# A decoder layer on 8 cores: outer taps of the first 127 tokens moved to GpSimd, convolution pairs and instruction order replanned

## The chip, the cores and the metric

One Trainium2 chip, eight cores, one launch. Every core computes one batch element on its own; nothing passes between the cores. The metric is device time in microseconds of the slowest core, lower is better.

## What is computed

For each core, `x` is 512 tokens by 256 features. Three sub-layers follow one another, each with a layer norm ahead and the input added behind (cut from the reference):

```python
x = x + attention(layernorm(x), Wq, Wk, Wv, Wo)     # 16 heads, scores squared, causal, divided by their sum
x = x + mix(layernorm(x), ctx)                      # (gelu(h @ ctx.T) * (h @ ctx.T)) @ ctx
x = x + ffn(layernorm(x), w1, conv_w, conv_b, w2)

def ffn(x, w1, conv_w, conv_b, w2):                 # d_model 256, d_hidden 1024
    h = bit_linear(x, w1)                           # rows of x rounded to 8 bits, weights to -1, 0, 1
    h = depthwise_conv1d(h, conv_w) + conv_b        # three taps along the tokens, per hidden channel
    return bit_linear(silu(h), w2)                  # again rounded to 8 bits per token
```

The second rounding needs, for each token, the largest magnitude over all 1024 hidden channels, so a token's down projection starts only when all its channels are through the silu.

## The kernel before

Tokens are cut into four tiles of 128. The hidden channels lie on the partitions in eight blocks `f` of 128, taken two at a time as four pairs `i`. Because a tap needs its neighbour token, the part behind the convolution is cut into four windows `w`: tokens 0 to 126, 127 to 254, 255 to 382 and 383 to 511. Tile `t` of the down projection uses window 1, 2, 3, 3.

Every engine has one in-order list of instructions, written out by hand at the end of its block; semaphores are all that ties the lists together. `ffn_up` (TensorE) and `up_scaled` (VectorE) write the hidden rows `hs`. The convolution of a window and pair then goes one of two ways, chosen by `PE_PAIRS`:

- On TensorE, `convolve` multiplies by three diagonal matrices (`diags`, built by GpSimd in `tap_diagonal`) and sums in PSUM; `silu_of_product` on ScalarE reads PSUM and adds the bias.
- On the other engines, `centre_tap` (ScalarE) makes the middle tap plus bias, `left_taps` and `right_taps` (VectorE, one instruction for each block) add the outer ones in place, and `silu` (ScalarE) follows.

Then `magnitudes` (ScalarE) takes absolute values into `hs`, `fold_pair`, `fold_to_one`, `max_of_last_pair` and `fold_last` (VectorE) take maxima over the blocks, `hidden_max_rows` (TensorE) turns them to tokens, `token_max`, `token_clip`, `token_inverse` (VectorE) make the scale, `spread_hidden_scales` and `s2B_copy` spread it, `scale_hidden` (VectorE) applies it, `round_hidden` rounds (two instructions on ScalarE for the pairs in `ROUNDED_ON_ACT`, one on VectorE for the others), `ffn_down` (TensorE) multiplies, `finish` (VectorE) adds the residual, and the rows are stored. GpSimd has, besides, the causal `mask`, and `rstd`, which takes the power -0.5 of a tile's variance.

Before, 9 of the 16 pairs are on TensorE (none of window 0, three of window 1, two of window 2, four of window 3). The other seven are 14 blocks, 28 instructions of VectorE.

Of the kernel before, what the change touches and what calls it, by code (L numbers as in the profile page):

```python
# [5 lines left out]
def decoder_layer(nc, x, ctx_rows, ctx_cols, w_qk, w_v, w_o, w_up, conv_w, conv_b, w_down, out):  # L6
# [9 lines left out]
    ALU = mybir.AluOpType  # L16
# [5 lines left out]
    P = 128  # L22
# [30 lines left out]
    PE_PAIRS = ((), (1, 2, 3), (0, 1), (0, 1, 2, 3))  # L53
    ROUNDED_ON_ACT = [(0, 0), (0, 2), (1, 0), (1, 1), (1, 2), (2, 1), (2, 3), (3, 1)]
    DIAG_BLOCKS = sorted({2 * i + n for pairs in PE_PAIRS for i in pairs for n in range(2)})

    with ExitStack() as stack:
# [6 lines left out]
        def each(name, count=T):  # L64
# [67 lines left out]
        am = sb("am", [P, L])  # L132
        mx4, mq4 = sb("mx4", [P, WINDOWS, 2]), sb("mq4", [P, WINDOWS, 2])
# [45 lines left out]
            sem("centre_ready"), sem("left_ready"), sem("conv_ready"), sem("silu_ready"))  # L179
        diag_ready, conv_in_psum = sem("diag_ready"), sem("conv_in_psum")  # L180
# [38 lines left out]
        def tapped(w, f):  # L219
            return TAPPED.index((w, f)) + 1  # L220

# [53 lines left out]
        def _(pool):  # L275
# [18 lines left out]

            def tap_diagonal(f, tap):
# [36 lines left out]
            tap_diagonal(0, 1)  # L332
            tap_diagonal(0, 2)
            tap_diagonal(1, 0)
            tap_diagonal(1, 1)
            tap_diagonal(1, 2)
# [4 lines left out]
            rstd(1, 0)  # L341
# [3 lines left out]
            mask(2, 0)  # L345
            mask(2, 1)
# [4 lines left out]
            tap_diagonal(5, 2)  # L351
            tap_diagonal(6, 0)
            tap_diagonal(6, 1)
            tap_diagonal(6, 2)
            rstd(1, 1)
# [3 lines left out]
            mask(3, 0)  # L359
            rstd(2, 0)  # L360
            mask(3, 1)
            rstd(2, 1)
            rstd(1, 2)
            rstd(1, 3)
            rstd(2, 2)
            rstd(2, 3)
# [3 lines left out]
        def _(act):  # L370
# [1094 lines left out]
```

## Time and profile before

| | us |
|---|---|
| three runs, median | 96.61 |
| lowest, highest | 96.35, 98.65 |
| the profiled execution, its own time | 96.0 |
| its span on the slowest core (core 4) | 94.2 |
| spans of all cores | 93.0 to 94.2 |

The span runs from the first to the last instruction of a core; 1.8 us of the profiled execution's time lie outside it. All rows of the trace below are core 4's. A row gives the start, the time taken and the engine; a group of a few instructions of one line is one row with its count.

### The profile page before, as it was taken

The page shows a single profiled execution, that of the slowest core. Times are in us where ns is not written, and L with a number is a line of the kernel's source. Part 1 is how long each engine was busy: PE and PEld are TensorE (multiplying, and loading weights), DVE is VectorE, ACT ScalarE, POOL GpSimd, SP SyncE. Part 2 cuts the span into 40 slices and gives each one's busy share as a digit, 9 for nine tenths or more (in the row PEclk, how much of TensorE's full clock was granted, in tenths as well). Part 3 has the DMA queues.
Part 4 walks back from the last instruction along what each step waited for, and adds up shares of the span by engine and source line. Part 5 has one row for each costly group of instructions (what it writes and reads, how often), then busy time and mean ns, then how long its engine had stood idle before and what let it go on. Part 6 is the DMA issues. An engine that isn't in the chain of part 4 may idle for free.

```text
span 94.2 us, 2597 instructions; the slowest of 8 cores (93.0 to 94.2 us)
## 1 busy us (share of the span) xinstructions
PE 85.6 (91%) x971; PEld 72.8 (77%) x971; DVE 69.1 (73%) x210; ACT 68.8 (73%) x153; POOL 30.2 (32%) x59
## 2 busy tenths in 40 slices
PE   4975799999998999999999999998999999958980
PEld 4955598798976797798777979887798999934650
DVE  2507509399927079948328999999999999999870
ACT  6242494677757677578697869999998999979700
POOL 6626344099998963084002200023001000000000
PEclk9999999999999999999999999999999999998599
DMA  1598899960000000000000000000000000000033
GB/s 52 142 241 202 309 360 220 292 199 0 7 0 0 3 7 0 0 10 3 0 0 0 7 0 0 7 0 0 0 7 0 0 3 0 0 0 0 7 111 111
DMA packets 4684, 5.42 MB, mean 58 GB/s; under 512 B 576, under 2 KB 4160, under 8 KB 4672
## 3 DMA queue, kind: packets, MB, share of 16 engines
q1 hardware_dynamic: 4672, 5.26, 19.0%
q8 instruction: 8, 0.13, 0.6%
q14 instruction: 4, 0.03, 0.1%
HBM read 4.73 MB, written 0.52 MB: 56 GB/s over the span
## 4 chain that ended last, share of the span: by engine, by line
PE 59%; ACT 18%; DVE 10%; issue 6%; DMA 3%; POOL 1%; SPq 1%; DVEq 0%; POOLq 0%
PE psum L1127 23%; PE psum L1178 12%; PE psum L1195 6%; PE psum L1240 6%; PE psum L1302 5%; ACT act_out L470 5%; DMA wqk_raw<-w_qk 3%; PE psum L1132 2%; ACT act_out L507 2%; ACT hs L496 2%; PE psum L1204 2%; ACT act_out L476 2%; DVE hs L832 2%; DVE act_out L904 2%; POOL wqk L286 1%
## 5 line engine op out<-in xcount | busy, mean ns | idle before, releaser
L428 ACT ACTIVATE A<-psum 128x1024 f32<-128x1024 f32 x20 | 19.6, 1022 | 7.8 <-PE psum L1178 7.3
L280 POOL TENSOR_TENSOR rs<-ve,neg_half 128x1 f32<-128x1 f32 x12 | 6.8, 568 | 27.1 <-DVE ve L663 27.1
L292 POOL TENSOR_SCALAR_AFFINE_SELECT A<-A 128x1024 f32<-128x1024 f32 x8 | 10.2, 1283 | 10.6 <-ACT A L428 10.6
L1127 PE MATMUL psum<-hs,diags 128*128 128x128 f32 (+1 forms) x108 | 13.5, 277 | 0.0
L1127 PEld LDWEIGHTS psum<-hs,diags 128*128 128x128 f32 x108 | 12.6, 192 | 0.4 <-issue 0.3
L1178 PE MATMUL psum<-qT,kT 32*128 32x256 f32 x160 | 11.5, 400 | 0.5 <-ACT qT L392 0.5
L1127 PE MATMUL psum<-xn1T,wqk 128*128 128x128 f32 x64 | 8.4, 280 | 1.6 <-POOL wqk L286 1.1
L299 POOL TENSOR_TENSOR diags<-ident,cw 128x128 f32<-128x128 f32 x24 | 9.7, 435 | 0.0
L1195 PE MATMUL psum<-A,V 128*32 128x128 f32 x320 | 9.6, 274 | 0.0
L1178 PEld LDWEIGHTS psum<-qT,kT 32*128 32x128 f32 x160 | 7.3, 184 | 2.8 <-issue 1.7
L1127 PEld LDWEIGHTS psum<-xn1T,wqk 128*128 128x128 f32 x64 | 7.8, 191 | 2.1 <-issue 1.3
L1195 PEld LDWEIGHTS psum<-A,V 128*32 128x32 f32 x320 | 8.5, 110 | 0.7 <-issue 0.3
L1127 PE MATMUL psum<-xn2T,ctxT 128*128 128x128 f32 x64 | 8.2, 278 | 0.5 <-ACT xn2T L445 0.5
L1127 PEld LDWEIGHTS psum<-xn2T,ctxT 128*128 128x128 f32 x64 | 7.6, 192 | 0.8 <-ACT xn2T L445 0.6
L1240 PE MATMUL psum<-ctxR,gT 128*128 128x256 f32 x32 | 8.1, 387 | 0.0
L1240 PEld LDWEIGHTS psum<-ctxR,gT 128*128 128x128 f32 x32 | 5.6, 190 | 1.2 <-issue 0.6
L470 ACT ACTIVATE act_out<-hs,cb,cw 128x127 f32<-128x127 f32 (+1 forms) x14 | 6.2, 484 | 0.4 <-DVE hs L832 0.3
L904 DVE TENSOR_TENSOR act_out<-act_out,s2B 128x256 f32<-128x256 f32 (+2 forms) x16 | 6.2, 422 | 0.3 <-ACT s2B L515 0.3
L507 ACT ACTIVATE act_out<-psum,cb 128x128 f32<-128x128 f32 (+1 forms) x18 | 5.6, 363 | 0.8 <-PE psum L1127 0.7
L1302 PE MATMUL psum<-w_dn_q,hq 128*128 128x256 bf16 x32 | 5.6, 343 | 0.4 <-ACT hq L485 0.4
L496 ACT ACTIVATE hs<-act_out 128x256 f32<-128x256 f32 (+2 forms) x15 | 5.7, 414 | 0.1
L832 DVE TENSOR_TENSOR hs<-psum,sB 128x512 f32<-128x512 f32 x8 | 5.4, 686 | 0.0
(104 smaller groups left out, 166.2 us busy)
## 6 DMA issues: line engine op xcount, KB each, us to landing
act_out<-w_up SPq DMA_DIRECT2D x1, 1024.0 KB, 8.7
act_out<-w_down SPq DMA_DIRECT2D x1, 1024.0 KB, 14.2
x_in<-x SPq DMA_DIRECT2D x4, 128.0 KB, 4.2
wqk_raw<-w_qk SPq DMA_DIRECT2D x4, 128.0 KB, 3.5
ctxT<-ctx_cols SPq DMA_DIRECT2D x1, 512.0 KB, 9.8
ctxR<-ctx_rows SPq DMA_DIRECT2D x1, 512.0 KB, 12.0
out<-xn SPq DMA_DIRECT2D x4, 128.0 KB, 2.1
wv<-w_v SPq DMA_DIRECT2D x1, 256.0 KB, 5.5
```

Of the source, the lines that this page charges most:

```text
L292: pool.affine_select(out=own, in_=own, compare_op=ALU.is_ge, fill=0.0, base=0, pattern=[[0, SIDE], [1, P]], channel_multiplier=-1).then_in ...
L299: pool.tensor_tensor(diag(f, tap), ident[:, :], cw[:, f, tap:tap + 1].to_broadcast([P, P]), ALU.mult).then_inc(diag_ready, 1)
L428: act.activation(A[:, group(t, side) % RING, j, :], psum[:, 2 * buf:2 * buf + 2, :].rearrange("p a n -> p (a n)"), ACT.Square, scale=QSCAL ...
L470: act.activation(cv[:, f, a:b], hs[:, f, a + 1:b + 1], ACT.Identity, scale=cw[:, f, 1:2], bias=cb[:, f:f + 1]).then_inc(centre_ready, 1)
L496: act.activation(parts(w, 2 * i, 2), act_out[:, 2 * i:2 * i + 2, a:b], ACT.Abs).then_inc(abs_ready[w], 1)
L507: ins = act.activation(act_out[:, f, a:b], psum[:, bank, n * HALF:n * HALF + b - a], ACT.Silu, bias=cb[:, f:f + 1])
L904: dve.tensor_tensor(act_out[:, 2 * i:2 * i + 2, a:b], act_out[:, 2 * i:2 * i + 2, a:b], s2B[:, a:b].unsqueeze(1).to_broadcast([P, 2, b - a ...
L1127: ins = pe.matmul(dst, lhsT, rhs, start=(n == 0), stop=(n == len(pairs) - 1))
L1178: ins = pe.matmul(psum[:, bank + r, m * 2 * P:(m + 1) * 2 * P], kT[row:row + ROWS, j, m, :], qT[row:row + ROWS, t, m, :, :].rearrange("p e ...
L1195: ins = pe.matmul(psum[32 * a:32 * a + 32, bank, g * P:(g + 1) * P], V1[:, j, GROUP * g + a, :], A[:, slot, j, at:at + P], start=(j == 0), ...
L1240: ins = pe.matmul(psum[:, bank, 0:D], gT[:, t % 2, c, :], ctxR[:, c, :], start=(c == 0), stop=(c == NC - 1))
L1302: ins = pe.matmul(psum[:, bank, 0:D], hq[:, f, t * P:(t + 1) * P], w_dn_q[:, f, :], start=(f == 0), stop=(f == NF - 1))
```

## The change

- `PE_PAIRS` becomes none, two, four and four: ten pairs on TensorE. Window 1 keeps pairs 2 and 3 on ScalarE and VectorE, window 0 all four.
- The outer taps of window 0 go to GpSimd. It has no instruction in use here that multiplies and adds, so `tap_product` writes a product of both blocks of a pair into `side_taps` and `tap_sum` adds it to the centre tap: four instructions of 128x2x127 for each pair, 16 in all, each sum waiting for the instruction ahead of it.
- `ROUNDED_ON_ACT` grows from eight pairs to ten; `s2B_copy` of windows 2 and 3 moves from ScalarE to VectorE, and other small copies change engine.
- All five lists, and the PSUM banks, are in a new order. On ScalarE all four `gelu` pairs stand ahead of the first `silu`, and its list has two table loads where it had four.

```diff
-    PE_PAIRS = ((), (1, 2, 3), (0, 1), (0, 1, 2, 3))
-    ROUNDED_ON_ACT = [(0, 0), (0, 2), (1, 0), (1, 1), (1, 2), (2, 1), (2, 3), (3, 1)]
+    PE_PAIRS = ((), (0, 1), (0, 1, 2, 3), (0, 1, 2, 3))
+    ROUNDED_ON_ACT = [(0, 0), (0, 1), (0, 3), (1, 0), (1, 1), (1, 2), (2, 1), (2, 2), (3, 0), (3, 2)]
+    POOL_TAPS = [(0, 0), (0, 1), (0, 2), (0, 3)]
...
+            def tap_product(w, i, tap):
+
+                a, b = WINDOW[w]
+                f, done = 2 * i, POOL_TAPS.index((w, i))
+                if tap == 0:
+                    pool.wait_ge(conv_loaded, 32)
+                    pool.wait_ge(centre_ready, tapped(w, f + 1))
+                    pool.wait_ge(hs_ready, 2 * LAST_TILE[w] + f // (NF // 2) + 1)
+                if done:
+                    pool.wait_ge(pool_conv_ready, done)
+                pool.tensor_tensor(side_taps[:, tap // 2, :, 0:b - a], hs[:, f:f + 2, a + tap:b + tap],
+                                   cw[:, f:f + 2, tap:tap + 1].to_broadcast([P, 2, b - a]),
+                                   ALU.mult).then_inc(side_tap_ready, 1)
+
+            def tap_sum(w, i, tap):
+
+                a, b = WINDOW[w]
+                f, done = 2 * i, POOL_TAPS.index((w, i))
+                pool.wait_ge(side_tap_ready, 3 * done + 1 + tap)
+                pool.tensor_tensor(cv[:, f:f + 2, a:b], cv[:, f:f + 2, a:b], side_taps[:, tap // 2, :, 0:b - a],
+                                   ALU.add).then_inc(side_tap_ready if tap == 0 else pool_conv_ready, 1)
...
             def silu(w, i):
                 a, b = WINDOW[w]
-                act.wait_ge(conv_ready, tapped(w, 2 * i + 1))
+                if (w, i) in POOL_TAPS:
+                    act.wait_ge(pool_conv_ready, POOL_TAPS.index((w, i)) + 1)
+                else:
+                    act.wait_ge(conv_ready, on_vector(w, 2 * i + 1))
```

The new order is seen at three places. First GpSimd's list, its end. Before, behind the last diagonals (L299) stand only masks (L292) and powers (L280):

```order
L299 TENSOR_TENSOR diags<-ident,cw 128x128 x3
L292 AFFINE_SELECT A<-A 128x1024 [waits squared]
L280 TENSOR_TENSOR rs<-ve,neg_half 128x1 [waits consts_ready,var2_ready]
L292 AFFINE_SELECT A<-A 128x1024 [waits squared]
L280 TENSOR_TENSOR rs<-ve,neg_half 128x1 [waits consts_ready,var2_ready]
L280 TENSOR_TENSOR rs<-ve,neg_half 128x1 [waits consts_ready,var1_ready] x2
L280 TENSOR_TENSOR rs<-ve,neg_half 128x1 [waits consts_ready,var2_ready] x2
```

Now the products (L311) and sums (L320) follow; the power of tile 2 of the third norm stands behind the fifth of them, and the power of tile 3, the last row below, behind all sixteen:

```order
L286 TENSOR_TENSOR rs<-ve,neg_half 128x1 [waits consts_ready,var1_ready]
L311 TENSOR_TENSOR side_taps<-hs,cw 128x2x127 [waits hs_ready,centre_ready,conv_loaded]
L311 TENSOR_TENSOR side_taps<-hs,cw 128x2x127
L320 TENSOR_TENSOR act_out<-act_out,side_taps 128x2x127 [waits side_tap_ready] x2
L311 TENSOR_TENSOR side_taps<-hs,cw 128x2x127 [waits hs_ready,pool_conv_ready,centre_ready,conv_loaded]
L286 TENSOR_TENSOR rs<-ve,neg_half 128x1 [waits consts_ready,var2_ready]
L311 TENSOR_TENSOR side_taps<-hs,cw 128x2x127 [waits pool_conv_ready]
...
L320 TENSOR_TENSOR act_out<-act_out,side_taps 128x2x127 [waits side_tap_ready] x2
L286 TENSOR_TENSOR rs<-ve,neg_half 128x1 [waits consts_ready,var2_ready]
```

Second, VectorE's list around `up_scaled` of tile 2 (L832 before, two in a row). Before, the row quantisation of tile 3 and the folds of window 1 (L856) stand ahead of it:

```order
L856 TENSOR_TENSOR hs<-hs 128x2x128 [waits abs_ready1]
L800 TENSOR_SCALAR mq<-mx,rs 128x1 [waits rstd2_ready,row_max_ready]
L805 RECIPROCAL sc<-mq 128x1 [waits row_max_clipped]
L810 TENSOR_SCALAR sdq<-mq,wmean 128x1 [waits wmean_ready,row_max_clipped]
L815 TENSOR_SCALAR rsc<-sc,rs 128x1 [waits row_inverse_ready]
L856 TENSOR_TENSOR hs<-hs 128x2x128 [waits folded1,abs_ready1]
L820 TENSOR_SCALAR xn<-xn,rsc 128x256 [waits row_scale_ready]
L832 TENSOR_TENSOR hs<-psum,sB 128x4x128 [waits xqT_ready,up_in_psum] x2
```

Now six of the eight remaining tap instructions (L885 left, L892 right) stand between `add_mix` of tile 3 (L838) and `up_scaled` of tile 2 (L876, the row with x2):

```order
L876 TENSOR_TENSOR hs<-psum,sB 128x4x128 [waits xqT_ready,up_in_psum]
L838 TENSOR_TENSOR x<-psum,x 128x256 [waits mix_in_psum]
L885 SCALAR_TENSOR_TENSOR act_out<-hs,cw,act_out 128x128 [waits centre_ready] x2
L699 BN_STATS st<-x 128x6 [waits x2_ready]
L892 SCALAR_TENSOR_TENSOR act_out<-hs,cw,act_out 128x128 [waits left_ready] x2
L885 SCALAR_TENSOR_TENSOR act_out<-hs,cw,act_out 128x128 [waits centre_ready] x2
L876 TENSOR_TENSOR hs<-psum,sB 128x4x128 [waits xqT_ready,up_in_psum] x2
```

Those six now wait for ScalarE's centre taps of window 1 and run on VectorE after the mix of tile 3 has been added.

Third, TensorE's list around `context_down` of tile 3 (L1240 before, L1275 after, four matmuls of the program). Before, one convolution pair (L1127 with `diags`, six matmuls) stands ahead of it, and eight behind:

```order
L1127 MATMUL psum<-hs,diags 128x128 x6
L1132 MATMUL psum<-ident,xn 128x128 x2
L1127 MATMUL psum<-xqT,w_up_q 128x128 x8
L1127 MATMUL psum<-xn2T,ctxT 128x128 x8
L1283 MATMUL psum<-ident,am 128x128
L1240 MATMUL psum<-ctxR,gT 128x256 x4
```

Now none stands ahead of it, and all ten stand behind, with the four `ffn_up` of tiles 2 and 3 between them:

```order
L1275 MATMUL psum<-ctxR,gT 128x256 x4
L1287 MATMUL psum<-identb,xq 128x128 x2
L1288 MATMUL psum<-ident,sdq 128x128
L1162 MATMUL psum<-hs,diags 128x128 x6
L1162 MATMUL psum<-xqT,w_up_q 128x128 x16
L1162 MATMUL psum<-hs,diags 128x128 x24
```

The mix of tile 3 is now the point where TensorE changes over from attention and mix to the convolutions.

## Rows read from the trace of the kernel before

**Rows 1.** The page, parts 1 and 4: busy time; share of the last chain.
```profile
PE 85.6 (91%) x971; PEld 72.8 (77%) x971; DVE 69.1 (73%) x210; ACT 68.8 (73%) x153; POOL 30.2 (32%) x59
PE 59%; ACT 18%; DVE 10%; issue 6%; DMA 3%; POOL 1%; SPq 1%; DVEq 0%; POOLq 0%
```

**Rows 2.** Windows: stretch, then busy PE, PEld, DVE, ACT, POOL, clock.
```profile
70.00:80.00 10.00, 9.87 (x104) 9.53 (x104) 9.88 (x34) 9.53 (x32) 0.55 (x1) 1.00 0.00 1
```

**Rows 3.** Waits of TensorE: who for whom, us in total, times, longest.
```profile
PE psum L1283 <- DVE am L875: 0.8, 1, 0.8
PE psum L1127 <- ACT xn2T L445: 0.5, 1, 0.5
PE psum L1132 <- DVE xn L776: 0.3, 1, 0.3
```

**Rows 4.** Timeline of TensorE: start, us; x counts passes, two per fp32 matmul.
```profile
48.81 1.15 PE L1178 MATMUL psum<-qT,kT 32*128 32x256 f32 x16
...
51.39 3.70 PE L1195 MATMUL psum<-A,V 128*32 128x128 f32 x128
...
66.85 1.98 PE L1240 MATMUL psum<-ctxR,gT 128*128 128x256 f32 x8
68.66 0.28 PE L1252 MATMUL psum<-identb,xq 128*128 128x128 bf16 x2
...
71.61 1.06 PE L1127 MATMUL psum<-xqT,w_up_q 128*128 128x128 bf16 x16
...
77.04 2.84 PE L1127 MATMUL psum<-hs,diags 128*128 128x129 f32 x24
...
81.63 1.50 PE L1127 MATMUL psum<-hs,diags 128*128 128x129 f32 x12
```

**Rows 5.** Timeline of GpSimd.
```profile
18.94 3.12 POOL L292 TENSOR_SCALAR_AFFINE_SELECT A<-A 128x1024 f32<-128x1024 f32 x2 [3.63 <-ACT A L428]
...
30.80 2.90 POOL L299 TENSOR_TENSOR diags<-ident,cw 128x128 f32<-128x128 f32 x8
...
42.44 1.09 POOL L292 TENSOR_SCALAR_AFFINE_SELECT A<-A 128x1024 f32<-128x1024 f32 x1
...
53.01 0.55 POOL L280 TENSOR_TENSOR rs<-ve,neg_half 128x1 f32<-128x1 f32 x1 [1.91 <-DVE ve L663]
...
63.78 0.79 POOL L280 TENSOR_TENSOR rs<-ve,neg_half 128x1 f32<-128x1 f32 x1 [1.06 <-DVE ve L663]
```

**Rows 6.** Timeline of VectorE.
```profile
19.40 1.71 DVE L752 TENSOR_SCALAR act_out<-act_out,wscale 128x2048 f32<-128x2048 f32 x1
...
36.18 1.27 DVE L752 TENSOR_SCALAR act_out<-act_out,wscale 128x2048 f32<-128x2048 f32 x1
...
53.00 0.60 DVE L841 SCALAR_TENSOR_TENSOR act_out<-hs,cw,act_out 128x127 f32<-128x127 f32 x2
...
63.74 0.42 DVE L856 TENSOR_TENSOR hs<-hs 128x254 f32<-128x254 f32 x1
```

**Rows 7.** Timeline of ScalarE.
```profile
64.61 1.28 ACT L452 ACT_TABLE_LOAD   x1
...
83.17 0.63 ACT L507 ACTIVATE act_out<-psum,cb 128x129 f32<-128x129 f32 x2 [0.42 <-PE psum L1127]
...
84.17 0.41 ACT L483 ACTIVATE act_out<-act_out 128x256 f32<-128x256 f32 x1
...
84.93 0.40 ACT L483 ACTIVATE act_out<-act_out 128x256 f32<-128x256 f32 x1
...
88.75 0.42 ACT L485 ACTIVATE hq<-act_out 128x258 bf16<-128x258 f32 x1
```

**Rows 8.** Windows near the end: columns as in group 2.
```profile
87.00:87.50 0.50, 0.50 (x5) 0.29 (x3) 0.22 (x3) 0.50 (x3) 0.00 (x0) 0.50 0.17 33
```

**Rows 9.** The chain that ended last, its end: start, us, what.
```profile
86.82 4.62 PE psum L1302 x28
...
91.47 0.48 DVE xn L919
```

More of the change, by code:

```diff
@@ L220, in tapped, with on_vector @@
             return TAPPED.index((w, f)) + 1
+        def on_vector(w, f):
+            return [k for k in TAPPED if (k[0], k[1] // 2) not in POOL_TAPS].index((w, f)) + 1
         def convolved(w, i):
@@ L332, in _ @@
             tap_diagonal(0, 1)
+            mask(2, 0)
+            mask(2, 1)
             tap_diagonal(0, 2)
@@ L620, in _ @@
-            round_hidden(0, 0)
-            silu_of_product(2, 1, 3)
-            silu(2, 2)
+            xqT_copy(3, 2)
+            silu_of_product(2, 1, 5)
+            silu_of_product(2, 2, 4)
+            silu_of_product(2, 3, 7)
+            s2B_copy(0, 3)
             magnitudes(2, 1)
             magnitudes(2, 2)
-            silu(2, 3)
+            magnitudes(2, 3)
             silu_of_product(3, 0, 2)
-            magnitudes(2, 3)
+            round_hidden(0, 0)
+            round_hidden(0, 1)
@@ L987, in _ @@
+            stats(1, 2)
+            denominator(3, 5)
+            moments(1, 2)
+            invert_denominator(3)
+            variance(1, 2)
+            divide(3, 5)
+            norm(1, 2)
+            add_mix(1, 4)
             stats(2, 1)
             moments(2, 1)
+            variance(2, 1)
             centre3(1)
-            variance(2, 1)
+            add_attention(3, 3)
+            up_scaled(0, 0, 7)
+            stats(1, 3)
             row_max(1)
-            add_attention(2, 7)
@@ L1022, in _ @@
+            up_scaled(0, 1, 4)
+            add_mix(2, 0)
             stats(2, 2)
-            norm(1, 3)
             moments(2, 2)
+            variance(2, 2)
+            row_max(2)
+            up_scaled(1, 0, 7)
+            row_clip(2)
+            gate(3, 0, 3)
+            row_undo(2)
+            row_inverse(2)
+            row_scale(2, -1)
+            gate(3, 1, 6)
+            up_scaled(1, 1, 5)
+            add_mix(3, 4)
+            left_taps(1, 2)
+            stats(2, 3)
+            right_taps(1, 2)
@@ new lines, in _ @@
+            context_down(3, 0, 4, (hs_ready, 2))
+            context_down(3, 1, 4, None)
+            xqT_transpose(2, 0, (x2_ready, 3))
+            convolve(1, 0, 1, (xn2T_ready[3], 1))
+            ffn_up(2, 0, 2, (xqT_ready, 2))
+            ffn_up(2, 1, 7, (hs_ready, 3))
+            convolve(1, 1, 3, (gated, 7))
+            convolve(2, 0, 6, (gated, 8))
+            convolve(2, 1, 5, (hs_ready, 4))
+            convolve(2, 2, 4, (x2_ready, 4))
+            hidden_max_rows(0, 0, (xqT_ready, 3))
@@ new lines, in _ @@
+            xqT_transpose(3, 2, (hs_ready, 5))
+            convolve(2, 3, 7, (hs_ready, 6))
+            ffn_up(3, 0, 1, (silu_ready, 5))
+            spread_hidden_scales(0, 3, (silu_ready, 6))
+            hidden_max_rows(1, 6, (silu_ready, 9))
+            ffn_up(3, 1, 0, (token_max_ready, 1))
+            convolve(3, 0, 2, (xqT_ready, 4))
+            convolve(3, 1, 5, (silu_ready, 10))
+            spread_hidden_scales(1, 4, (silu_ready, 11))
+            convolve(3, 2, 1, (hs_ready, 7))
```

514 lines of the change are left out of this document (235 added, 279 removed).

## The prediction

> **What bounds the kernel now.** Read the page's first and fourth parts first. TensorE is busy 91% of the span and makes 59% of the chain that ended last; GpSimd is busy 32% [rows 1]. The windows then show what these means over the span hide, a late stage in which everything is full: between 70 and 80 us TensorE, VectorE and ScalarE are each busy over 95%, GpSimd 0.55 us in ten [rows 2]. So the change moves work from one full engine (VectorE) to the one idle engine, but it also adds a pair to another full one (TensorE). Which of the full ones ends last is read from the waits: in its 94 us TensorE waits for ScalarE or VectorE only 0.5 and 0.3 us ahead of the last convolution, and 0.8 us behind it [rows 3]. TensorE's timeline agrees: from the mix of tile 3, which gives way at 68.66, to the last pair, ending at 83.13 (81.63 + 1.50), one row follows the other [rows 4]. I therefore take TensorE's list as the path up to 83.13, and what follows, 11.1 us to the end of the span, as the tail: the last silu, the maxima, the scale, rounding, down projection, `finish` (0.48) and the store [rows 7, 9].
>
> **The change, part by part.** All times are for the profiled execution, 96.0 us with a span of 94.2; the median of the runs is 0.6 above it, and I add that at the end. About 2%, some 1.9 us, is what a measurement of this kernel can tell from no change.
>
> *One pair more on TensorE.* Two pairs are 24 passes in 2.84 us, so a pair is 1.4 [rows 4]. Its place is behind the mix of tile 3, on the path: +1.4.
>
> *VectorE relieved.* Of 28 tap instructions 20 go; two take 0.60 [rows 6], so 6.0 us leave, and two fewer rounding instructions against two more `s2B` copies change little. Where TensorE ends last this is worth only TensorE's waits for the others. Ahead of the last pair those are 0.5 + 0.3 [rows 3]; short hesitations between groups, which the waits leave out, I put at 0.2, an estimate. The bounds are 0 and 1.6 (the waits twice over); I take -1.0, nearest to the rows.
>
> *Attention first, mix later.* TensorE's work is only reordered. As a check: before, the mix of tile 3 gives way at 68.66 with one pair done ahead of it; without that pair and 1.0 us of waits this is 66.3. The eight pairs and the rest behind took 14.5 (83.13 - 68.66); two more make 17.3, and 66.3 + 17.3 = 83.6, which is 1.4 - 1.0 later than 83.13, the same sum. ScalarE saves two table loads, 1.28 each [rows 7], 2.6 in all, hidden for the same reason: it waits for TensorE instead.
>
> *Sixteen instructions on GpSimd.* The nearest row is the diagonals, eight products of 128 elements in 2.90, 0.36 each [rows 5]. One of 254 elements costs between 0.49 (the mask takes 1.09 for 1024 elements, so 0.13 for the 126 more) and 0.72 (all in proportion). Since a product reads two operands as the diagonals do, I take 0.65, nearer the upper end. When they start: scores of the last tile ended at 49.96 before; TensorE has put off 3.4 us of mix there, so 46.5. Behind it stand 3.7 for the last values, 2.0 for a mix, 0.5 for `ffn_up` and 29 smaller passes at 0.12 or 0.25 (rates of the same rows), 4.5: about 57 [rows 4]. With `up_scaled` and two centre taps, 58.5. Sixteen at 0.65 and one power (0.55) then end at 69.5, undisturbed. ScalarE reaches `silu(0, 3)` at about 70.3 by its list, and TensorE feels it only if that starts after 71.2. So the work itself is covered, by nearly 2 us. The power of tile 2, behind the fifth instruction, is asked for at about 62, when GpSimd comes to it; no DMA is added or moved.
>
> For the same taps VectorE needed 16 instructions of 0.30 on that scale, 4.8 us; GpSimd needs 10.4. The Trainium skill ("GPSIMD Engine Reference", section 3, Performance versus the Vector engine) advises against elementwise work there, at about half VectorE's speed; its 4497 ns for 2048 elements would give an estimate of 0.56 us each, and GpSimd would end 1.4 us sooner.
>
> *The two engines in each other's way.* This is the costly part, and rows show it. Two masks that overlap a rounding of weights on VectorE take 3.12 where one alone takes 1.09, and that rounding takes 1.71 against 1.27 alone [rows 5, 6]. A power of GpSimd beside a `fold_pair`, which has two inputs in SBUF like a tap, takes 0.79 against 0.55: a wait of 0.24 [rows 5, 6]. They take turns. In the new order six tap instructions of window 1 stand on VectorE ahead of `up_scaled` of tile 2, from about 66.7, just while GpSimd works through its last six. Each waits between nothing and a whole GpSimd instruction, 0.65; from the two waits seen, 0.24 and 0.44, I take 0.33, so 2.0 for six. Queued behind them are `up_scaled` of tile 2 and then everything of VectorE; waiting for it is `convolve(2, 0)`. Undisturbed, `up_scaled` would end 1.0 us before TensorE comes to that pair. So +1.0 on the path; bounds 0 and 6 x 0.65 - 1.0 = 2.9.
>
> Here a row speaks against the price: a tap beside a power shows nothing, two in 0.60 and the power at its 0.55 [rows 5, 6]. The power began 0.01 later and reads one column, so I give it less weight than the fold.
> The Trainium skill ("SBUF — State Buffer", section Who interferes with whom) has it that a VectorE instruction with two SBUF inputs and a GpSimd instruction that reads SBUF block one another, the later one until the first is done. The fold's row agrees, the tap's does not show it. By that rule taps collide too and the sum is +1.5; by the tap's row it is +0.5.
>
> *The tail.* ScalarE now rounds eight pairs behind its last silu, before six. A pair is 0.76 (84.93 - 84.17), so 6.1 us, where before 5.4 passed from the end of that silu at 83.8 to 89.17, two `s2B` copies included [rows 7]: +0.7 on ScalarE. The cover is TensorE: 28 passes of the down projection take 4.62 and end at 91.44, over 2 us after ScalarE's last rounding, because the clock granted there is half, 1.2 GHz, after a stretch in which TensorE waited [rows 3, 8, 9]. I take +0.1; bounds -0.7 (the slower clock gone) and +0.7.
>
> Sum: +1.4 - 1.0 + 1.0 + 0.1 = **+1.5**. Span 95.7, the execution 97.5, the median **98.1 us**, 1.6% slower: within 2%, near its edge.
>
> **Rivals.**
> 1. *No collision of taps* (0.20). The middle term goes: +0.5, 97.1. For it: the tap beside the power. Against it: the fold.
> 2. *GpSimd itself ends last* (0.22), slower. Its sixteen instructions are one after the other, each sum waiting for the one ahead, and each may wait 0.24 for VectorE. At 0.72 + 0.24 they end at 58.5 + 15.4 + 0.55 = 74.4. ScalarE's list stops at `silu(0, 3)`; behind it stand the reads of five convolution banks and `xqT_copy(3)`, for which `ffn_up(3, 0)` waits. From 71.2 on each microsecond passes on: +3.2, with the first terms +0.5, so 100.3. The power of tile 3 stands behind all sixteen too. It decides when an instruction with its wait exceeds (71.2 - 59.05) / 16 = 0.76. For it: no row shows such an instruction, and the bound of 0.72 is close. Against it: at 0.65 there is room.
> 3. *TensorE has slack that the busy share hides* (0.05), faster. Ends of matmuls are modelled; if ScalarE and VectorE set the pace from 50 to 83 us, the two table loads come off: -2.6, 94.0. Against it: waits of TensorE under 1 us in 75.
>
> **How the numbers follow.** The forecast has 0.53. Its own terms, not all at their bounds together, spread by about 0.9 to either side, 97.2 to 99.0, and about a third of it lies over 1.9 us. Slower by over 2%: 0.22 + 0.16 = 0.38. Faster: 0.05. Within: 0.57. The range leaves out rival 3 and the last tenth above: at the low end the waits' bound, no collision and the faster tail, 1.4 - 1.6 - 0.7 = -0.9, so 95.7; at the high end rival 2, 100.4.
>
> **What would show it.** `convolve` of window 3 should end about 1.4 us later than 83.13, near 84.5. The mix of tile 3 should give way near 66.3, the scores of the last tile end near 46. GpSimd's instructions should read 0.6 to 0.75 with some over 0.8; taps on VectorE over 0.5 where they meet them; TensorE should wait about 1 us ahead of `convolve(2, 0)` for `hs`, in place of its waits before. The forecast is wrong if the mix ends much earlier than 66, if ScalarE waits for GpSimd ahead of `silu(0, 3)`, or if the tail from the last pair differs from 11.1 us by over a microsecond.

## The result, and the profile after

The changed kernel takes 100.22 us (median of five runs, 98.87 to 101.17) where the kernel before, on the same chip, takes 96.55: **1.032 times as long, 95% interval 1.026 to 1.038**. A second series, e12 below, gave 1.030 (1.023 to 1.037). So it is slower by about 3.1 us; the forecast was 1.5 slower, 98.1. The ratio takes only the executions within 1.5% of the fastest of each kernel (98.87, 99.30 and 100.22 us of the changed one, 96.28 to 96.61 of the one before), and so lies below 1.038, the ratio of the two medians.

In the profiled execution of the changed kernel the core of the page, 7, lost some 3 us at the start, where its granted clock was 0.50 between 10 and 15 us; other cores of the same execution, and of the kernel before, show 1.00 there. I therefore read core 3, with its clock at 1.000 in both traces: its span went from 93.0 to 95.8 us. The page itself, parts 1 and 4, answers [rows 1]:

```profile
PE 89.2 (90%) x983; PEld 75.7 (76%) x983; DVE 65.7 (66%) x191; ACT 66.0 (66%) x151; POOL 40.8 (41%) x75
PE 75%; ACT 9%; issue 6%; DVE 4%; DMA 2%; POOL 2%; ACTq 0%; POOLq 0%
```

VectorE and ScalarE are each about 3 us less busy, GpSimd 10.6 more, TensorE 3.6 more, and TensorE's share of the last chain rose from 59% to 75%. By these totals the two relieved engines seem to have room everywhere. The windows of core 3 show that they have not. First the kernel before, from the end of its last scores to the end of the last matmul of the mix of tile 3, and from there to the end of the last convolution (columns as in [rows 2]: busy PE, PEld, DVE, ACT, POOL):

```profile
49.00:67.80 18.80, 18.30 (x245) 16.08 (x245) 17.94 (x64) 17.55 (x39) 2.44 (x4) 1.00 0.01 2
67.80:82.10 14.30, 14.16 (x141) 13.65 (x139) 14.12 (x50) 13.38 (x45) 0.55 (x1) 1.00 0.01 2
```

The same two stretches of the changed kernel; here the line of the later stretch stands first:

```profile
66.40:84.90 18.50, 17.25 (x167) 16.49 (x164) 17.70 (x55) 16.44 (x53) 4.85 (x7) 1.00 0.01 1
46.00:66.40 20.40, 19.89 (x257) 17.76 (x254) 13.90 (x49) 12.54 (x31) 9.13 (x16) 1.00 0.01 2
```

Call them stretch A (up to the mix) and stretch B (behind it). Of the two, only A shows the relief: VectorE falls from 17.94 to 13.90 and ScalarE from 17.55 to 12.54 there, while TensorE has no more room than before (0.50 us idle, then 0.51). In B all three have some 3 us *more* to do: TensorE 14.16 to 17.25, VectorE 14.12 to 17.70, ScalarE 13.38 to 16.44. The two pairs on TensorE were known; the other two engines got the work of window 0, as one row of ScalarE shows. Before, core 3, its four `silu` stand well ahead of the mix:

```profile
59.59 1.33 ACT L476 ACTIVATE act_out<-act_out 128x254 f32<-128x254 f32 x4
```

Changed, core 3, they stand behind it, because the new order puts them behind the last gelu, the centre taps of window 1 and one table load (67.85 to 69.13), and because GpSimd delivers its last two pairs only at 67.72 and 70.66; magnitudes, folds and the row maxima of window 0 follow them. The second row is `silu(0, 3)`, the third the copy of tile 3's transposed rows, ahead of which ScalarE waits for TensorE:

```profile
69.14 0.72 ACT L523 ACTIVATE act_out<-act_out 128x254 f32<-128x254 f32 x2
...
71.13 0.40 ACT L523 ACTIVATE act_out<-act_out 128x254 f32<-128x254 f32 x1
...
76.30 0.38 ACT L501 ACTIVATE xqT<-psum 128x256 bf16<-128x256 bf16 x1 [0.78 <-PE psum L1288]
```

TensorE's timeline, changed kernel, core 3, answers [rows 4]: the last scores, the last `context_up`, the mix of tile 3, the transposes behind it, `convolve(1, 1)`, the row that begins with `convolve(2, 0)`, the transposes of tile 3, `ffn_up(3, 0)` and the last pair.

```profile
44.96 1.15 PE L1213 MATMUL psum<-qT,kT 32*128 32x256 f32 x16
...
61.56 1.16 PE L1162 MATMUL psum<-xn2T,ctxT 128*128 128x128 f32 x8 [0.51 <-ACT xn2T L489]
...
64.45 1.97 PE L1275 MATMUL psum<-ctxR,gT 128*128 128x256 f32 x8
66.25 0.27 PE L1287 MATMUL psum<-identb,xq 128*128 128x128 bf16 x2
...
68.71 1.56 PE L1162 MATMUL psum<-hs,diags 128*128 128x128 f32 x12
71.51 4.25 PE L1162 MATMUL psum<-hs,diags 128*128 128x128 f32 x36 [1.24 <-issue]
...
75.87 0.28 PE L1287 MATMUL psum<-identb,xq 128*128 128x128 bf16 x2
...
77.44 0.61 PE L1162 MATMUL psum<-xqT,w_up_q 128*128 128x128 bf16 x8
...
83.41 1.50 PE L1162 MATMUL psum<-hs,diags 128*128 128x129 f32 x12
```

The mix gives way (the next row starts) at 66.25, in the kernel before at 67.64 on this core, each about 0.17 us ahead of the end of its last matmul, where A ends and B begins; the last convolution ends at 84.91 instead of 82.10. The wait of 1.24 us ahead of `convolve(2, 0)` is new, and from there to the last pair no row shows a wait; the wait for `xn2T` is as long as in [rows 3]. From the last convolution to the end of the span pass 10.85 us, before 10.87.

VectorE, same core, from `norm` of tile 3 (first row) and then without a gap from `add_mix(3)`: taps of window 1 (L885 left, L892 right), `up_scaled` of tile 2 (L876), and at the end the rounded rows of tile 3.

```profile
59.49 0.62 DVE L713 TENSOR_SCALAR xn<-x,mv,rs 128x256 f32<-128x256 f32 x1
...
66.45 0.42 DVE L838 TENSOR_TENSOR x<-psum,x 128x256 f32<-128x256 f32 x1 [0.73 <-PE psum L1275]
66.80 1.07 DVE L885 SCALAR_TENSOR_TENSOR act_out<-hs,cw,act_out 128x128 f32<-128x128 f32 x2
67.79 0.41 DVE L699 BATCH_NORM_STATS2 st<-x 128x6 f32<-128x256 f32 x1
68.13 1.14 DVE L892 SCALAR_TENSOR_TENSOR act_out<-hs,cw,act_out 128x128 f32<-128x128 f32 x2
69.19 1.62 DVE L885 SCALAR_TENSOR_TENSOR act_out<-hs,cw,act_out 128x128 f32<-128x128 f32 x2
70.73 1.27 DVE L876 TENSOR_TENSOR hs<-psum,sB 128x512 f32<-128x512 f32 x2
71.93 0.17 DVE L703 BATCH_NORM_AGGREGATE mv<-st 128x2 f32<-128x6 f32 x1
72.02 0.58 DVE L892 SCALAR_TENSOR_TENSOR act_out<-hs,cw,act_out 128x128 f32<-128x128 f32 x2
...
75.52 0.29 DVE L869 TENSOR_SCALAR xq<-xn 128x256 bf16<-128x256 f32 x1
```

Six taps take 3.83 us while GpSimd works; the two behind its end take 0.58, close to the 0.60 in [rows 6]. GpSimd, same core, its first and last pair (L311 products, L320 sums) and the power of tile 3:

```profile
58.79 1.18 POOL L311 TENSOR_TENSOR side_taps<-hs,cw 128x254 f32<-128x254 f32 x2
59.92 1.58 POOL L320 TENSOR_TENSOR act_out<-act_out,side_taps 128x254 f32<-128x254 f32 x2
...
67.89 1.23 POOL L311 TENSOR_TENSOR side_taps<-hs,cw 128x254 f32<-128x254 f32 x2 [0.17 <-ACT act_out L514]
69.08 1.58 POOL L320 TENSOR_TENSOR act_out<-act_out,side_taps 128x254 f32<-128x254 f32 x2
72.74 0.92 POOL L286 TENSOR_TENSOR rs<-ve,neg_half 128x1 f32<-128x1 f32 x1 [2.08 <-DVE ve L707]
```

GpSimd ends at 70.66, ScalarE comes to `silu(0, 3)` at 71.13 without waiting, and GpSimd itself waits 2.08 us ahead of the power: it does not end last.

### The profile page after: what moved, and what is told of

The parts are those of the page before. It is cut to its first block, busy times and chain, and to the rows that moved or that the text cites. A ratio compares the mean times of both kernels' runs of the same rounds, so it can differ in the third digit from the quotient of the medians.

```text
span 99.5 us, 2625 instructions; the slowest of 8 cores (95.8 to 99.5 us)
## 1 busy us (share of the span) xinstructions
PE 89.2 (90%) x983; PEld 75.7 (76%) x983; DVE 65.7 (66%) x191; ACT 66.0 (66%) x151; POOL 40.8 (41%) x75
## 4 chain that ended last, share of the span: by engine, by line
PE 75%; ACT 9%; issue 6%; DVE 4%; DMA 2%; POOL 2%; ACTq 0%; POOLq 0%
PE psum L1162 39%; PE psum L1213 12%; PE psum L1230 9%; PE psum L1275 6%; PE psum L1167 3%; ACT hq L532 3%; ACT act_out L530 2%; DMA x_in<-x 2%; PE psum L1337 2%; PE psum L1239 2%; DVE hs L876 1%; POOL wqk L292 1%; ACT act_out L514 1%; ACT qT L436 1%; ACT gl L496 1%
## 5 line engine op out<-in xcount | busy, mean ns | idle before, releaser
L1162 PE MATMUL psum<-hs,diags 128*128 128x128 f32 (+1 forms) x120 | 14.7, 276 | 1.2 <-issue 1.2
L1162 PEld LDWEIGHTS psum<-hs,diags 128*128 128x128 f32 x120 | 13.9, 192 | 1.6 <-issue 1.6
L298 POOL TENSOR_SCALAR_AFFINE_SELECT A<-A 128x1024 f32<-128x1024 f32 x8 | 8.6, 1091 | 10.4 <-ACT A L472 10.3
L1213 PE MATMUL psum<-qT,kT 32*128 32x256 f32 x160 | 12.4, 426 | 0.2 <-ACT qT L436 0.2
L1162 PE MATMUL psum<-xn1T,wqk 128*128 128x128 f32 x64 | 9.4, 300 | 2.0 <-POOL wqk L292 1.6
L327 POOL TENSOR_TENSOR diags<-ident,cw 128x128 f32<-128x128 f32 x24 | 11.3, 503 | 0.0
L1162 PEld LDWEIGHTS psum<-xn1T,wqk 128*128 128x128 f32 x64 | 8.5, 208 | 3.2 <-issue 2.4
L1275 PE MATMUL psum<-ctxR,gT 128*128 128x256 f32 x32 | 7.8, 387 | 0.0
L827 DVE TENSOR_TENSOR x<-psum,x_in 128x256 f32<-128x256 f32 x4 | 1.7, 425 | 7.8 <-PE psum L1162 7.8
L514 ACT ACTIVATE act_out<-hs,cb,cw 128x127 f32<-128x127 f32 (+1 forms) x12 | 5.5, 488 | 1.9 <-DVE hs L876 1.9
L1275 PEld LDWEIGHTS psum<-ctxR,gT 128*128 128x128 f32 x32 | 5.7, 189 | 1.0 <-issue 0.3
L320 POOL TENSOR_TENSOR act_out<-act_out,side_taps 128x254 f32<-128x254 f32 x8 | 5.9, 742 | 0.3
L876 DVE TENSOR_TENSOR hs<-psum,sB 128x512 f32<-128x512 f32 x8 | 5.4, 684 | 0.6 <-PE psum L1162 0.6
```

What stands on the lines that cost most here:

```text
L298: pool.affine_select(out=own, in_=own, compare_op=ALU.is_ge, fill=0.0, base=0, pattern=[[0, SIDE], [1, P]], channel_multiplier=-1).then_in ...
L327: pool.tensor_tensor(diag(f, tap), ident[:, :], cw[:, f, tap:tap + 1].to_broadcast([P, P]), ALU.mult).then_inc(diag_ready, 1)
L514: act.activation(cv[:, f, a:b], hs[:, f, a + 1:b + 1], ACT.Identity, scale=cw[:, f, 1:2], bias=cb[:, f:f + 1]).then_inc(centre_ready, 1)
L876: dve.tensor_tensor(hs[:, n * u:n * (u + 1), t * P + 1:(t + 1) * P + 1], psum[:, bank, :].rearrange("p (f t) -> p f t", f=n), sB[:, t, :]. ...
L1162: ins = pe.matmul(dst, lhsT, rhs, start=(n == 0), stop=(n == len(pairs) - 1))
L1213: ins = pe.matmul(psum[:, bank + r, m * 2 * P:(m + 1) * 2 * P], kT[row:row + ROWS, j, m, :], qT[row:row + ROWS, t, m, :, :].rearrange("p e ...
```

## The experiments

The table gives both stretches of every run, and the ratio to the kernel before on the same chip where it could be had. The ratios are known to 0.5 to 1.2%; the stretches of one run agree on its eight cores within 0.04 us, so tenths are read from them. Differences between cores arise ahead of A and behind B, where the tail takes 10.4 to 11.8 us.

| kernel | A, us | B, us | ratio (95%) |
|---|---|---|---|
| before | 18.87 | 14.30 | 1 |
| changed | 20.32 | 18.49 | 1.032 (1.026 to 1.038) |
| e12, changed again | 20.31 | 18.49 | 1.030 (1.023 to 1.037) |
| e1, GpSimd small | 20.10 | 17.08 | 1.012 (1.006 to 1.018) |
| e2, `up_scaled` first | 20.32 | 18.30 | - |
| e3, short pair ahead | 20.31 | 18.49 | 1.027 (1.018 to 1.036) |
| e4, short pair behind | 20.31 | 18.30 | 1.027 (1.020 to 1.034) |
| e5, three pairs | 20.31 | 18.35 | 1.036 (1.025 to 1.048) |
| e6, GpSimd small, short pair | 20.09 | 17.08 | 1.020 (1.015 to 1.024) |
| e7, VectorE's taps small | 20.31 | 17.08 | 1.016 (1.011 to 1.020) |
| e8, before with small taps | 18.86 | 14.30 | - |
| e9, three loads smaller | 20.09 | 16.55 | 1.016 (1.008 to 1.023) |
| e10, three pairs, taps later | 20.32 | 17.74 | 1.023 (1.015 to 1.031) |
| e11, GpSimd and ScalarE small | 20.10 | 16.85 | 1.010 (1.004 to 1.017) |

**e1: GpSimd's instructions made small.**

```diff
-pool.tensor_tensor(side_taps[:, tap // 2, :, 0:b - a], hs[:, f:f + 2, a + tap:b + tap], ...
+pool.tensor_tensor(side_taps[:, tap // 2, :, 0:8], hs[:, f:f + 2, a + tap:a + 8 + tap], ...
```

(the same in `tap_sum`.)

> The sixteen tap instructions of GpSimd stay in place but work on 8 columns each, so most of the side taps of the first 127 tokens are left out; every order is that of the changed kernel. Theory A, turn-taking: the six taps of window 1 on VectorE are slow because they alternate with GpSimd. Then they read 0.30 each, the wait of 1.24 us ahead of convolve(2, 0) shrinks to under 0.3, the last convolution of an undisturbed core ends near 83.8 instead of 84.9, and the kernel is 1.1 us faster than the changed one, 1.6 to 1.8% slower than before. Theory B, the order alone: the taps stand ahead of up_scaled of tile 2, whoever else works. Then taps and the wait stay within 0.3 of what they were and the time stays 2.8 to 3% above before.

Measured: B falls by 1.41, A by 0.22, the ratio to 1.012. VectorE of e1, core 4, whose mix ends at 66.44; the first row is `norm` of tile 3 again:

```profile
59.74 0.40 DVE L713 TENSOR_SCALAR xn<-x,mv,rs 128x256 f32<-128x256 f32 x1
...
66.82 0.61 DVE L885 SCALAR_TENSOR_TENSOR act_out<-hs,cw,act_out 128x128 f32<-128x128 f32 x2
...
68.72 1.28 DVE L876 TENSOR_TENSOR hs<-psum,sB 128x512 f32<-128x512 f32 x2
```

TensorE there passes from `convolve(1, 1)` to the pairs of window 2 in one row of 48 passes, without a wait:

```profile
68.74 5.58 PE L1162 MATMUL psum<-hs,diags 128*128 128x128 f32 x48
...
80.47 1.50 PE L1162 MATMUL psum<-hs,diags 128*128 128x129 f32 x12
```

Theory A holds, theory B falls: alone, two taps take 0.61, beside GpSimd 1.07 to 1.62. The two engines in each other's way cost 1.63 us in all, 0.5 more than theory A had. The 0.22 in A are the `norm`, 0.40 instead of 0.62, which stands on the way to `xn2T`: a place the prediction did not name.

**e7: the mirror, VectorE's taps of window 1 on 8 columns.**

```diff
 def left_taps(w, i):
+    e = a + 8 if w == 1 else b
-        dve.scalar_tensor_tensor(out=cv[:, f, a:b], in0=hs[:, f, a:b], ...
+        dve.scalar_tensor_tensor(out=cv[:, f, a:e], in0=hs[:, f, a:e], ...
```

(and in `right_taps`.)

> The mirror: GpSimd works in full, and the eight taps of window 1 on VectorE work on 8 columns (most side taps of pairs (1, 2) and (1, 3) left out). Theory A with D (VectorE's queue behind the mix of tile 3 is the bound, through those taps): the wait ahead of convolve(2, 0) goes and the stretch from the mix to the last convolution falls to 17.1, as with small GpSimd instructions; 1.3 to 1.5 us faster than the changed kernel. Rival K (GpSimd itself is late, and silu of window 0 with it): the stretch stays above 18, and TensorE's wait moves behind a silu.

Measured: B 17.08, to 0.01 that of e1, with GpSimd at full work and done as late as ever. So VectorE's queue is what made TensorE wait; GpSimd's own lateness (rival K) costs nothing further. That both mirrors stop at 17.08 points to another limit there, which e6, e9 and e11 look for.

**e2: `up_scaled` of tile 2 ahead of the taps.**

```diff
-left_taps(1, 2)
 stats(2, 3)
-right_taps(1, 2)
-left_taps(1, 3)
 up_scaled(2, 0, 2)
 up_scaled(2, 1, 7)
+left_taps(1, 2)
+right_taps(1, 2)
+left_taps(1, 3)
```

> Nothing is left out: on VectorE up_scaled(2, 0) and up_scaled(2, 1) move ahead of the six taps of window 1. Theory A (what is queued ahead of up_scaled makes TensorE wait): the wait of 1.24 us ahead of convolve(2, 0) goes, the last convolution ends near 83.8, 1.1 us faster than the changed kernel. Theory C, every engine is full there: the taps come later, silu of window 1 and with it ScalarE's list moves back by as much, TensorE waits for a free bank or for the tile 3 rows instead, and less than 0.4 us is won. GpSimd and VectorE go on alternating in either case, so taps over 0.5 each.

Measured: B 18.30, only 0.19 won. TensorE of e2, core 2 (mix ends at 67.36): no wait ahead of `convolve(2, 0)` any more, but one for the rounded rows of tile 3.

```profile
69.65 5.58 PE L1162 MATMUL psum<-hs,diags 128*128 128x128 f32 x48
75.57 0.33 PE L1318 MATMUL psum<-ident,am 128*128 128x128 f32 x1 [0.34 <-DVE am L919]
76.61 0.29 PE L1287 MATMUL psum<-identb,xq 128*128 128x128 bf16 x2 [0.71 <-DVE xq L869]
```

Theory C holds, though the wait came back through VectorE's own list and not through ScalarE's: the taps delay the row chain of tile 3 (moments, maximum, scale, rounding), and that has no slack. Moving the wait does not remove it.

**e3 and e4: a pair of TensorE with one tap instead of three, ahead of the wait (1, 0) or behind it (2, 3).**

```diff
-[(diag(f, tap), hs[:, f, a + tap:b + tap]) for tap in range(3)])
+[(diag(f, tap), hs[:, f, a + tap:b + tap]) for tap in (range(1) if (w, i) == (1, 0) else range(3))])
```

> convolve(1, 0), the pair that stands on TensorE ahead of the wait, multiplies one tap instead of three (two taps of that pair are left out): 8 of 12 passes fewer, some 0.95 us. Theory D, VectorE's queue sets the path from the end of the mix of tile 3 to convolve(2, 0): TensorE only waits longer there, 2.1 to 2.2 us instead of 1.24, and the time moves by less than 0.2 us. Theory E, TensorE's list sets it, as in the sum of the prediction (+1.4 for a pair): 0.95 us faster.

Measured: B 18.49, nothing won. TensorE of e3, core 5, spends the time that the pair no longer needs on waits. The one ahead of `convolve(2, 0)` grows to 1.54 only, not to 2.1; the rest goes on a new one ahead of `ffn_up` of tile 2, for ScalarE's copy of that tile's scale:

```profile
67.85 1.07 PE L1162 MATMUL psum<-xqT,w_up_q 128*128 128x128 bf16 x16 [0.41 <-ACT sB L503]
68.76 1.56 PE L1162 MATMUL psum<-hs,diags 128*128 128x128 f32 x12
71.85 4.26 PE L1162 MATMUL psum<-hs,diags 128*128 128x128 f32 x36 [1.54 <-issue]
```

Theory D holds for the time, theory E, the one of my sum, does not. The new wait of 0.41 says besides that a pair shortened at this place can give back only part of its time, whoever sets the path behind it.

> convolve(2, 3), a pair behind the wait, multiplies one tap instead of three (two taps of that pair are left out). Both theories let TensorE set the path from convolve(2, 0) to the last convolution: it ends 0.95 us earlier, near 83.95 on an undisturbed core, and the kernel is 0.9 to 1.0 us faster than the changed one. If VectorE or ScalarE sets the pace there instead, under 0.3 us is won and new waits of TensorE appear behind that pair.

Measured: B 18.30, 0.19 won of 0.95. Behind the short pair TensorE of e4, core 3, waits for ScalarE's copy of the scale and VectorE's maximum:

```profile
76.89 0.62 PE L1162 MATMUL psum<-xqT,w_up_q 128*128 128x128 bf16 x8 [0.20 <-ACT sB L503]
...
77.97 0.44 PE L1318 MATMUL psum<-ident,am 128*128 128x128 f32 x2 [0.35 <-DVE am L919]
```

So my expectation, which I had thought common to both theories, missed; the clause behind it, VectorE or ScalarE setting the pace, is what happened.

**e6: e1 and e3 together.**

> The small GpSimd instructions of the first experiment (8 columns, most side taps of the first 127 tokens left out) and convolve(1, 0) with one tap instead of three (two taps left out) together. Theory H (with GpSimd out of the way TensorE's own list sets the path, so the pair more has its price of 1.4 us there): the stretch from the mix of tile 3 to the last convolution falls from 17.07 to about 16.1, and the kernel is 0.95 us faster than with small GpSimd instructions alone, within 0.3% of before. Rival D (VectorE's queue sets it even then): under 0.3 us, as when this pair alone was shortened.

Measured: B 17.08, as in e1 to 0.01. Theory H falls as stated: even with GpSimd out of the way, this pair made shorter gains nothing. Part of that is again the wait of 0.41 for ScalarE's copy of tile 2's scale (e6, core 5). Rival D had the number, but the rows name ScalarE rather than VectorE. In e1, core 4, ScalarE runs without a gap up to the copy of tile 3's rows at 75.42, for which `ffn_up(3, 0)` waits, while TensorE's transposes for it began at 74.26:

```profile
73.89 1.67 ACT L543 ACTIVATE hs<-act_out 128x256 f32<-128x256 f32 x5
75.42 0.40 ACT L501 ACTIVATE xqT<-psum 128x256 bf16<-128x256 bf16 x1
```

**e11 and e9: ScalarE's magnitudes on 8 columns as well, with the whole list of TensorE (e11) or with the short pair (e9).**

```diff
+e = a + 8 if w < 3 else b
-act.activation(parts(w, 2 * i, 2), act_out[:, 2 * i:2 * i + 2, a:b], ACT.Abs)
+act.activation(hs[:, 2 * i:2 * i + 2, a:e], act_out[:, 2 * i:2 * i + 2, a:e], ACT.Abs)
```

> GpSimd's instructions on 8 columns and ScalarE's magnitudes of windows 0 to 2 on 8 columns; TensorE's list is whole (most side taps of the first 127 tokens and most of the maxima's inputs are left out). Theory L: TensorE has no gap left in this stretch, so it sets it alone, and it stays within 0.15 us of 17.07. Rival P (ScalarE alone is the bound once GpSimd is out of the way, TensorE has slack): it falls by 0.5 us or more.

> All three loads behind the mix of tile 3 made smaller at once: GpSimd's instructions on 8 columns, convolve(1, 0) with one tap instead of three, and the magnitudes of windows 0 to 2 on ScalarE on 8 columns (most side taps of the first 127 tokens, two taps of one pair, and most of the maxima's inputs are left out). Theory L (behind the mix three queues end within a few tenths of one another, ScalarE's at 75.4, so each cut alone shows nothing): with all three the stretch from the mix to the last convolution falls below 16.4, from 17.07 with small GpSimd instructions, with or without the short pair. Rival M (something else, the row chain of tile 3 on VectorE with its copies, sets 17.07): it stays above 16.9.

Measured: e11 16.85, 0.23 won; e9 16.55, 0.53 won. Both fall between the bounds I had set, so neither L nor its rivals is confirmed as stated. The trace of e11 says more. Stretch B of its core 4:

```profile
66.63:83.47 16.84, 16.84 (x166) 16.43 (x164) 15.72 (x55) 14.05 (x53) 0.92 (x1) 1.00 0.00 1
```

TensorE is busy through the whole of it. Since ends of matmuls are modelled, a tenth or two of waiting can hide in such a figure (e1 shows 17.03 of 17.08 and still lost 0.23 to ScalarE); so far as that, TensorE's own list sets B in e11. Theory L has the cause, and its bound of 0.15 us was too narrow. What the three runs of this set show together: the short pair is worth 0.00 while ScalarE's list is full, and 0.30 once it is lighter; the lighter ScalarE is worth 0.23 with the whole list of TensorE. Queues of different engines end within a few tenths of one another here, so one cut alone shows little. In e9, core 3, one wait of TensorE is left in B, the one of e3 and e6; behind it TensorE is as full as in e11:

```profile
67.98 1.07 PE L1163 MATMUL psum<-xqT,w_up_q 128*128 128x128 bf16 x16 [0.42 <-ACT sB L503]
```

That wait takes the larger part of what the short pair gives back; 0.30 of the 0.95 is left.

**e8: the kernel before, its 20 taps that go on 8 columns.** The edit is that of e7 in the kernel before, for window 0 and pair (1, 0).

> The kernel before, with the 20 tap instructions that the change takes from VectorE (window 0 and pair (1, 0)) on 8 columns each (most side taps of these pairs left out), in the old order. Theory P, the term of the prediction: VectorE relieved by some 4.5 us saves TensorE its waits, 1.0 us, 1% faster than before. Theory Q: these taps stand where VectorE has room, TensorE waits for other things there (norm chain of tile 3), and under 0.3 us is won, within 0.3% of before.

Measured: A 18.86 and B 14.30, those of the kernel before. The windows of e8, core 4, over the same two stretches:

```profile
49.90:68.70 18.80, 18.29 (x244) 16.08 (x245) 15.71 (x65) 17.50 (x39) 2.44 (x4) 1.00 0.01 2
68.70:83.00 14.30, 14.11 (x142) 13.65 (x139) 14.06 (x50) 13.45 (x45) 0.55 (x1) 1.00 0.01 2
```

VectorE has 2.2 us less to do in A (17.94 before; small taps still cost something, so less relief than the 4.5 I had counted on) and TensorE gains nothing: theory Q. This is the most direct measurement of a term of the prediction, though in the old order and for a third of the forecast relief.

**e5 and e10: three pairs on GpSimd, the fourth on VectorE.**

```diff
-POOL_TAPS = [(0, 0), (0, 1), (0, 2), (0, 3)]
+POOL_TAPS = [(0, 0), (0, 1), (0, 2)]
 gate(3, 1, 6)
+left_taps(0, 3)      # e5
 up_scaled(1, 1, 5)
+right_taps(0, 3)     # e5
+left_taps(0, 3)      # e10
 add_mix(3, 4)
+right_taps(0, 3)     # e10
```

> Nothing is left out. GpSimd takes three pairs of the first 127 tokens instead of four; the fourth, (0, 3), goes to VectorE, its left taps between the last gate and up_scaled(1, 1) and its right taps just ahead of the mix of tile 3, where VectorE idles 0.73 us. Theory F (VectorE has room ahead of the mix of tile 3 and none behind it, and GpSimd's tail lies behind it): GpSimd ends near 67.8 instead of 70.6, only the first taps of window 1 meet it, the wait ahead of convolve(2, 0) falls below 0.5, and from the end of the mix to the end of the last convolution pass 17.3 to 17.7 us instead of 18.5: 0.8 to 1.1 us faster than the changed kernel. Rival G (the taps collide wherever they stand, and the added ones delay the mix of tile 3): the mix ends 0.4 us later or more, and under 0.4 us is won in all.

> Nothing is left out. As in the run with three pairs on GpSimd, but VectorE's left taps of pair (0, 3) stand behind up_scaled(1, 1) and its right taps behind the mix, so that ScalarE's centre taps of window 1 do not wait. Theory N (in that run the gain was lost because ScalarE waited 1.25 us for up_scaled(1, 1)): ScalarE does not wait there, and the stretch from the mix to the last convolution takes 17.3 to 17.8 us, 0.7 to 1.2 us less than in the changed kernel. Rival O (four taps more in VectorE's full stretch cost what the contention gave back): 18.2 us or more, no gain.

Measured: e5 18.35, hardly a gain: theory F falls. Rival G has the number, under 0.4 us won, but not the reason, for the mix was not later. ScalarE of e5, core 7, names the reason: its centre taps of window 1 wait for the `up_scaled(1, 1)` that I had put the taps ahead of.

```profile
67.34 1.26 ACT L510 ACTIVATE act_out<-hs,cb,cw 128x128 f32<-128x128 f32 x3 [1.25 <-DVE hs L872]
```

With the taps behind it, in e10, B falls to 17.74, 0.75 less than in the changed kernel: theory N. On core 3 of e10 the wait ahead of `convolve(2, 0)` is 0.48:

```profile
70.98 4.25 PE L1160 MATMUL psum<-hs,diags 128*128 128x128 f32 x36 [0.48 <-issue]
```

e10 computes everything and is the best version of the changed kernel that I found. At 1.023 it still does not reach the kernel before, and no run points to a version that beats it.

**e12: the changed kernel again.**

> The changed kernel once more, beside the others on the same chip: 2.6 to 3.8% over before, the stretch from the mix of tile 3 to the last convolution 18.5 us.

Measured: as expected.

## Why the prediction was right or wrong

The direction held, the size was half of what came: 1.5 us forecast, 3.1 measured. The time lies just inside the range, but in a case (slower by over 2%) to which I gave 0.38, not in the likeliest. That it lies inside is luck: the range ends at 100.4 only because of rival 2, whose mechanism did not occur.

- **The step that failed: "I therefore take TensorE's list as the path", with its term -1.0 for VectorE's relief.** The taps that go stand in A, where VectorE waited for others; TensorE's waits there are for the norm chain of tile 3, and stayed (0.51 for `xn2T`). e8 measures a relief of 2.2 us at 0.0. The mix gave way 1.4 us earlier on core 3 (1.45 between the medians of the eight cores), nearly the pair that is no longer ahead of it, instead of the 2.4 forecast. On core 4, whose rows the forecast used, it came at 66.39, close to the forecast 66.3, but single cores differ ahead of A by more than this term: without core 7 the gain runs from 0.1 to 2.3 us. The waits were misread, too: the view of [rows 3] also has 0.5 us each for `qT` and `xn1T` ahead of the last convolution, and two of 0.4 behind it. For B the step was wrong because [rows 2] showed three full engines, and I followed one. In the changed kernel VectorE's taps and the row chain of tile 3 behind them set the pace up to `ffn_up(3, 0)`, close behind them ScalarE's list; e3 and e4 show that TensorE's list alone does not. TensorE's list is the floor under these queues, reached at 16.85 in e11.
- **The collision, +1.0, was mis-sized: 1.6 us** (e1). Its direct part was right: six taps cost 3.83 instead of 1.82 us (0.61, 0.60 and 0.61 in e1), 2.0 as forecast, and TensorE's wait for `up_scaled` is 1.24 where about 1 was forecast. Wrong was the deduction of 1.0 us of slack. I looked for it at the first waiter, `convolve(2, 0)`; but the row chain of tile 3, queued on VectorE behind the same taps, had none (e2). And the 0.22 at `norm` were missing. Of the two rows that spoke for different prices, the fold's in [rows 6] was the right one to follow. By the Trainium skill ("SBUF — State Buffer", section Who interferes with whom) a VectorE instruction with two SBUF inputs and a GpSimd instruction that reads SBUF block one another; the taps of the changed kernel agree, with 1.07 to 1.62 us for two where 0.61 is the time of two alone; GpSimd's products and sums beside them hardly lengthened.
- **The pair, +1.4.** On TensorE the two pairs more behind the mix and the one less ahead of it are there as counted, and this part of the mechanism holds. Of the 4.19 us by which B grew, the collision is 1.41 (e1), ScalarE's fuller list 0.23 (e11 against e1), and the 2.55 that are left in e11, where TensorE is busy throughout, are its own list, where two pairs were counted at 2.8. Against them stand the 1.23 by which A is longer in e11 and the 2.8 (core 3 of the changed kernel) to 3.1 (median of the cores of e11) by which the last scores end earlier, so the reordered list of TensorE costs 0.7 to 1.0 us, less than 1.4. The 0.4 to 0.7 between them is what is left of the -1.0; which part of the new order gives it stays open. Added up: 0.7 to 1.0, 0.23 and 1.63 make 2.6 to 2.9, where 2.8 (core 3) and 3.1 (ratio) were measured.
- **The tail, +0.1:** the size is right, 10.85 us after 10.87 on core 3, but a tenth cannot be read here (10.6 to 11.6 on the eight cores). The reason given was the slower clock, and core 3 does not have it: its granted clock is 1.00 to the end of the down projection in both kernels. That end comes 7.94 us after the last convolution (92.85), before 7.57 (89.67), so 0.37 is passed on there, and the stretch behind it is shorter by as much; why is not shown. **GpSimd's speed:** right; a product takes 0.61 and a sum 0.73 us (medians of core 3), 0.67 in the mean, and none is over 0.8. They begin at 58.8 and end at 70.7, about 1 us later than forecast, with one power and gaps of 0.17 between pairs, of which I had not thought. The cover was 0.5 us at `silu(0, 3)`, not nearly 2.
- **The rivals.** No collision: refuted by e1. GpSimd itself last: its time, 100.3, is close to what was measured, but not its mechanism; ScalarE did not wait for `silu(0, 3)`, and e7 with GpSimd in full is as fast as e1. TensorE with hidden slack: the engines it named do set the pace in part of B, but the relief it hoped for lay in A, and the sign was the opposite.

## What to carry to other kernels

When a change moves work from engine to engine, add up each engine's work for every stretch between two joins, not for the span: relief ahead of a join that another engine sets is worth nothing, and late results of a slow engine push their consumers into a stretch that is full. The slack behind a delayed instruction is the smallest of everything that is queued behind it on its own engine, not that of its first waiter. Where several queues end within tenths of one another, one cut alone measures zero; cut two together before calling a load free.

## What the hardware showed that I had not expected

Between these taps and GpSimd's products and sums the loss is one-sided. Beside GpSimd's stream of back-to-back instructions VectorE's taps took up to 2.7 times as long, but GpSimd's hardly lengthened: two products took 1.23 and two sums 1.58 us beside full taps, 1.18 and 1.58 ahead of any tap (its first pair), and in e7, with the taps on 8 columns, 1.18 and 1.53. This does not hold for every meeting of the two: in [rows 5] GpSimd lost more than VectorE, two masks taking 3.12 us where one alone takes 1.09. Making VectorE's instructions small does not always take the wait away either: two of 8 columns took 0.36 to 0.85 us in e7 beside GpSimd. In e1, with 16 elements each, GpSimd's products and sums still take 0.22 us, about a third of their 0.61 and 0.73 with 254 elements. VectorE's rows of e7, core 3, left taps on 8 columns:

```profile
66.91 0.36 DVE L886 SCALAR_TENSOR_TENSOR act_out<-hs,cw,act_out 128x8 f32<-128x8 f32 x2
...
67.95 0.72 DVE L886 SCALAR_TENSOR_TENSOR act_out<-hs,cw,act_out 128x8 f32<-128x8 f32 x2
```

GpSimd's rows of e7 over the same time, its last pair:

```profile
68.03 1.18 POOL L311 TENSOR_TENSOR side_taps<-hs,cw 128x254 f32<-128x254 f32 x2 [0.17 <-ACT act_out L514]
69.17 1.53 POOL L320 TENSOR_TENSOR act_out<-act_out,side_taps 128x254 f32<-128x254 f32 x2
```

The products and sums stand back to back at their usual length, while VectorE's second pair of taps takes twice the first; what in GpSimd's stream each pair of taps met is not shown.
